# Windowed attention: values as the stationary operand, result kept with features on partitions

### What is the reference?

```python
DEPTH, HEADS, DIM_HEAD, WINDOW = 6, 16, 64, 32

def local_attention(q, k, v):            # b, h, n, d
    bq = q.reshape(b, h, nw, w, d)
    bk2, bv2 = look(bk), look(bv)        # the window before and this one: 2w keys
    sim = jnp.einsum('bhwie,bhwje->bhwij', bq, bk2) * QK_SCALE
    sim = jnp.where(mask, -jnp.finfo(sim.dtype).max, sim)
    attn = jax.nn.softmax(sim, -1)
    out = jnp.einsum('bhwij,bhwje->bhwie', attn, bv2)
    return out.reshape(b, h, n, d)

def attn_layer(x, Wqkv, qs, ksc, Wo):
    ...
    out = local_attention(q, k, v)
    out = out.transpose(0, 2, 1, 3).reshape(b, n, INNER)
    return out @ Wo
```

### Which lines change?

In `attend` the two operands change places: the values are the stationary operand (32 keys x 64 features) and the transposed probabilities stream (32 columns). The result has the 64 features of a head on partitions, the odd heads on the upper 64, and the loop goes by pairs of heads, with the key half outside and the head of the pair inside. What VectorE transposed is now copied as it is by ScalarE (`keep_out`), at other places in the order of the two engines. The output projection's weights are laid out on the host to match.

```diff
--- before.py
+++ after.py
@@ -129,7 +129,7 @@
         rs = sb("rs", [P, 2, HEADS])
         prob = sb("prob", [P, 2, HEADS, 2 * W])
         probT = sb("probT", [P, 2, 2, HP, 2, W])
-        oT = sb("oT", [P, 2, GB, 4, 2, W])
+        oT = sb("oT", [P, 2, GB, HP, W])
         xcs = sb("xcs", [P, UT])
         lv = sb("lv", [P, UT])
         rv = sb("rv", [P, UT])
@@ -479,15 +479,16 @@
                         pe.wait_ge(v_kept[g], 16 * (u // NG + 1))
                 if first == 1 and part == 0:
                     pe.wait_ge(s[f"mm_half{w}"], after(u))
-                for h in range(8 * part, 8 * part + 8):
-                    q, row, hp, r = h // 4, h % 4, h // 2, h % 2
+                for hp in range(4 * part, 4 * part + 4):
                     for half in range(2):
-                        for b in (first, first + 2):
-                            mm = pe.matmul(
-                                big[32 * row:32 * row + 32, slot, 256 * b + 64 * q:256 * b + 64 * q + 64],
-                                probT[32 * b:32 * b + 32, w, r, hp, half, :],
-                                v[g][32 * b:32 * b + 32, w + half, DH * h:DH * h + DH],
-                                start=(half == 0), stop=(half == 1), skip_group_check=True)
+                        for r in range(2):
+                            h = 2 * hp + r
+                            for b in (first, first + 2):
+                                mm = pe.matmul(
+                                    big[64 * r:64 * r + 64, slot, 256 * b + 32 * hp:256 * b + 32 * hp + 32],
+                                    v[g][32 * b:32 * b + 32, w + half, DH * h:DH * h + DH],
+                                    probT[32 * b:32 * b + 32, w, r, hp, half, :],
+                                    start=(half == 0), stop=(half == 1), skip_group_check=True)
                 if part == 1:
                     mm.then_inc(s[f"mm_half{w}" if first == 0 else f"mm_O{w}"], 1)
 
@@ -498,7 +499,7 @@
                 pe.wait_ge(s["x_ready"], after(u - 1))
                 for k in range(8):
                     mm = pe.matmul(bank_y, wo_s[:, k, :],
-                                   oT[:, :, :, k // 2, k % 2, :].rearrange("p w b i -> p (w b) i"),
+                                   oT[:, :, :, k, :].rearrange("p w b i -> p (w b) i"),
                                    start=(k == 0), stop=(k == 7), skip_group_check=True)
                 mm.then_inc(s["mm_Y"], 1)
 
@@ -786,6 +787,12 @@
                     act.wait_ge(v_kept[g], 16 * (u // NG + 1))
                 act.activation(v[g][:, 1 + w, :], big[:, slot, :], ACT.Copy).then_inc(s[f"cp_V{w}"], 1)
 
+            def keep_out(w, slot, u):
+                act.wait_ge(s[f"mm_O{w}"], after(u))
+                act.wait_ge(s["mm_Y"], after(u - 1))
+                act.activation(oT[:, w].rearrange("p b h i -> p (b h i)"), big[:, slot, :],
+                               ACT.Copy).then_inc(s[f"oT{w}"], 1)
+
             def exponents(w, u):
                 act.wait_ge(s[f"sub{w}"], after(u))
                 act.activation(prob[:, w], prob[:, w], ACT.Exp, scale=16.0).then_inc(s[f"exp{w}"], 1)
@@ -817,6 +824,8 @@
                     norms("Q1", b)
                 if a is not None:
                     squares("K0", 2, a)
+                if t is not None:
+                    keep_out(1, 0, t)
                 if b is not None:
                     keep_q(1, 0, b)
                 if a is not None:
@@ -835,6 +844,9 @@
                     keep_k(0, 1, a)
                     squares("Q1", 0, a)
                     keep_q(0, 1, a)
+                if b is not None:
+                    keep_out(0, 2, b)
+                if a is not None:
                     norms("K1", a)
                 if t is not None:
                     load_set(GELU_SET)
@@ -994,11 +1006,6 @@
                 dve.transpose(probT[:, w].rearrange("p r h q i -> p (r h q i)"),
                               prob[:, w].rearrange("p h j -> p (h j)")).then_inc(s[f"probT{w}"], 1)
 
-            def turn_out(w, slot, u):
-                dve.wait_ge(s[f"mm_O{w}"], after(u))
-                dve.wait_ge(s["mm_Y"], after(u - 1))
-                dve.transpose(oT[:, w].rearrange("p b q e i -> p (b q e i)"), big[:, slot, :]).then_inc(s[f"oT{w}"], 1)
-
             def residual1(u):
                 dve.wait_ge(s["mm_Y"], after(u))
                 dve.wait_ge(s["mm_xc"], after(u - 1))
@@ -1033,8 +1040,6 @@
 
             for i in range(N + 2):
                 a, b, t = stages(i)
-                if t is not None:
-                    turn_out(1, 0, t)
                 if a is not None:
                     rope("K0", 2, a)
                     sums("K0", a)
@@ -1063,8 +1068,6 @@
                     rope("Q1", 0, a)
                 if t is not None:
                     gated(0, t)
-                if b is not None:
-                    turn_out(0, 2, b)
                 if a is not None:
                     row_max(0, 1, a)
                 if t is not None:
@@ -1164,7 +1167,7 @@
     a = {n: np.asarray(t) for n, t in locals().items() if n not in ("bacc", "run_bass_kernel_spmd")}
     f = np.float32
 
-    wo = a["L0_ffn_Wo"].reshape(L, 4, 4, 2, 32, D).transpose(0, 2, 4, 1, 3, 5).reshape(L, P, 8 * D)
+    wo = a["L0_ffn_Wo"].reshape(L, HP, P, D).transpose(0, 2, 1, 3).reshape(L, P, HP * D)
     w2 = np.zeros((L, P, 3, D), f)
     b1 = np.zeros((L, P, 6), f)
     for k, (f0, fn) in enumerate(FB):
```

### What does the profiler show before the change?

One profiled execution on the slowest core, in us unless ns is written; L12 is line 12 of the kernel. 1 busy time (PEld: TensorE's weight loads), 2 busy tenths in 40 slices (PEclk: granted clock), 3 DMA queues, 4 the chain that ended last, 5 costly groups with the idle time before them and its releaser, 6 DMA issues.

```text
span 2263.8 us, 97293 instructions
## 1 busy us (share of the span) xinstructions
PE 2158.7 (95%) x43488; PEld 1422.5 (63%) x43621; DVE 1627.1 (72%) x2715; ACT 957.5 (42%) x1608; POOL 1207.3 (53%) x1337
## 2 busy tenths in 40 slices
PE   4899999999999999999999999999999889999997
PEld 2566666666666666666666666666666655545454
DVE  4888888888888888888878888888888522423233
ACT  1454555545454554545454545455454311110110
POOL 3766676766666676767666676667777300000000
PEclk8999999999999999999999999999999868996988
DMA  2001011010110001110111010111001000000000
GB/s 101 31 22 40 31 59 50 31 40 22 68 44 37 31 31 59 40 41 32 40 49 49 32 40 22 59 40 50 31 31 40 31 1 1 1 6 5 1 5 5
DMA packets 22504, 76.39 MB, mean 34 GB/s; under 512 B 3537, under 2 KB 5074, under 8 KB 21842
## 3 DMA queue, kind: packets, MB, share of 16 engines
q1 hardware_dynamic: 22098, 70.30, 8.3%
HBM read 18.91 MB, written 1.05 MB: 9 GB/s over the span
## 4 chain that ended last, share of the span: by engine, by line
PE 90%; DVE 5%; issue 3%; ACT 2%; POOL 1%; SPq 0%; DMA 0%; DVEq 0%; POOLq 0%
PE big L435 24%; PE big L486 16%; PE big L444 8%; PE low L500 7%; PE low L540 7%; PE big L687 7%; PE big L463 7%; PE big L692 4%; PE low L550 3%; PE big L457 2%; ACT gates L858 1%; PE low L515 1%; DVE hist L1114 1%; PE low L509 1%; DVE new_part L1112 1%
## 5 line engine op out<-in xcount | busy, mean ns | idle before, releaser
L435 PE MATMUL big<-wqkv_s,x 128*128 128x512 f32 x1152 | 570.8, 626 | 13.5 <-issue 7.2
L328 POOL TENSOR_TENSOR rot<-rot 128x1024 f32<-128x1024 f32 x192 | 453.2, 2360 | 215.3 <-DVE rot L961 215.3
L486 PEld LDWEIGHTS big<-v,probT 32*32 32x32 f32 x24576 | 330.0, 104 | 137.7 <-issue 133.2
L486 PE MATMUL big<-v,probT 32*32 32x64 f32 x24576 | 394.9, 220 | 12.0 <-issue 8.4
L347 POOL TENSOR_TENSOR rot<-rot,rn 128x1024 f32<-128x1024 f32 x192 | 365.1, 1902 | 11.3
L435 PEld LDWEIGHTS big<-wqkv_s,x 128*128 128x128 f32 x1152 | 203.4, 193 | 203.7 <-issue 176.0
L960 DVE TENSOR_TENSOR rot<-big,tab 128x1024 f32<-128x1024 f32 x192 | 232.3, 1210 | 95.4 <-ACT sq L755 81.7
L755 ACT ACTIVATE sq<-big 128x1024 f32<-128x1024 f32 x192 | 196.4, 1023 | 240.2 <-PE big L435 240.2
L687 PEld LDWEIGHTS big<-hist,cellh 128*128 128x128 f32 x1024 | 160.1, 216 | 134.5 <-DVE hist L1114 127.0
L1111 DVE SCALAR_TENSOR_TENSOR kept_part<-gates,hist 128x8 f32<-128x8 f32 x256 | 42.9, 167 | 277.6 <-ACT gates L858 271.3
L353 POOL TENSOR_TENSOR prob<-prob,rs 128x1024 f32<-128x1024 f32 x96 | 182.5, 1901 | 105.0 <-DVE rs L989 104.9
(11 more groups left out here) (121 smaller groups left out, 2728.6 us busy)
## 6 DMA issues: line engine op xcount, KB each, us to landing
kT<-kT SPq DMA_DIRECT2D x48, 512.0 KB, 3.1
v<-v SPq DMA_DIRECT2D x48, 512.0 KB, 2.9
wqkv_s<-wk SPq DMA_DIRECT2D x6, 512.0 KB, 4.5
wqkv_s<-wq SPq DMA_DIRECT2D x6, 512.0 KB, 3.6
wqkv_s<-wv SPq DMA_DIRECT2D x6, 512.0 KB, 3.5
wo_s<-wo SPq DMA_DIRECT2D x6, 512.0 KB, 3.5
w_s<-w SPq DMA_DIRECT2D x6, 341.0 KB, 3.0
w_s<-w SPq DMA_DIRECT2D x6, 192.0 KB, 2.5
```

Of the source, the lines that this page charges most:

```text
L328: pool.tensor_tensor(rot[:, buf, :], rot[:, buf, :], rot2[:, buf, :], ALU.add).then_inc(s["add_" + name], 1)
L435: mm = pe.matmul(big[:, slot, 512 * half:512 * half + 512], x[:, g, 2 * c + w].rearrange("p b i -> p (b i)"), wqkv_s[:, INNER * k + 512 * ...
L486: mm = pe.matmul(big[32 * row:32 * row + 32, slot, 256 * b + 64 * q:256 * b + 64 * q + 64], probT[32 * b:32 * b + 32, w, r, hp, half, :], ...
```

### What were the times without the change?

| | |
|---|---|
| time, median of 3 (lowest, highest) | 2256.29 us (2251.85, 2269.4) |
| the profiled execution: time, span | 2265.57 us, 2263.8 us |
| PE busy | 2158.7 us (95%), 43488 instructions |
| PEld busy | 1422.5 us (63%) |
| DVE busy | 1627.1 us (72%) |
| ACT busy | 957.5 us (42%) |
| POOL busy | 1207.3 us (53%) |
| granted TensorE clock, mean | 0.958 of full |

### Faster or slower?

The edit cost 2.3% of the run time.

| | before | after |
|---|---|---|
| time, median (lowest, highest) | 2256.92 us (2251.85, 2269.4) | 2312.37 us (2296.08, 2325.71) |
| the profiled execution: time, span | 2265.57 us, 2263.8 us | 2325.71 us, 2323.9 us |
| PE busy | 2158.7 us | 2220.8 us |
| PEld busy | 1422.5 us | 1499.4 us |
| DVE busy | 1627.1 us | 1516.0 us |

Each column is of four runs. The changed kernel is slower: 1.0234 times the time of before (95% interval 1.0153 to 1.0315), 55 us by the medians. Its four runs are 30 us apart, and their mean granted clock goes with it: 0.966 in the run of 2296.08 us, 0.952 in that of 2325.71 us.

What follows compares the result with a forecast made beforehand. The prediction took TensorE to bound the kernel wherever the change acts. Shorter attention pieces gave 19 us and shorter waits 2 us, together 21 us, so 2235 us, range 2185 to 2350.

Steps and rivals of the forecast that it cites:

- TensorE bounds the kernel: Wherever the change acts, TensorE is the limit; attention products are 16% of the chain of waits, 361 us.
- Copies for transposes save TensorE's wait: Attention result, two per unit: ScalarE copies ready 0.23 us sooner than VectorE transposes, worth at most 11 us, probably 3.
- The second copy delays the first GELU: ScalarE in each unit: GELU about a microsecond later, hidden part still just in time for the third widening product.
- Rotation over four tiles instead of two: Attention products: four distinct tiles before reuse shorten each of 384 pieces by 0.05 us, 19 us in all.
- If issue sets the rate: Attention products: if issue and rotation set the pace, a piece falls by 0.05 us despite 64 loaded columns.
- The rival: Attention products: doubled load columns lengthen a piece by perhaps 0.25 us, 96 us in all; slower by over 1%: 0.37.

### Why was the prediction wrong?

The forecast was 2235 us, faster by 1%, and the kernel took 2312.37 us, slower by 2.3% (1.5 to 3.2%).

**The main cause: the 64-column weight loads set the rate of the attention products.** With the loads cut back to 32 columns, and order, number of tiles in rotation and streamed columns left as changed, a piece (one stretch of 32 attention products) fell from 1.063 to 0.683 us and the kernel to 2184.8 us. With the streamed columns doubled instead, it grew by 0.027 us only. The lengths of a piece in the trace (medians), every one with the same number of instructions:

| weights loaded | columns streamed | tiles in rotation | a piece | |
|---|---|---|---|---|
| 32 | 64 | 2 | 0.942 us | the kernel before |
| 32 | 64 | 4 | 0.874 us | before, new loop order |
| 32 | 64 | 8 | 0.785 us | before, groups of four heads |
| 32 | 32 | 4 | 0.683 us | changed, loads halved |
| 64 | 32 | 2 | 1.083 us | changed, old loop order |
| 64 | 32 | 4 | 1.063 us | the changed kernel |
| 64 | 64 | 4 | 1.090 us | changed, streaming doubled |

A load half as wide also makes the tile half as wide; a fixed cost of the wider tile, apart from its load, isn't excluded. There are 384 pieces, all on the chain that ends the kernel: 384 x (1.063 - 0.942) = 46 us. The period of one unit at full clock says the same, 36.81 us after and 35.84 us before, 48 x 0.97 = 47 us. The medians are 55 us apart; the remaining 8 us is within the spread of the runs, 30 us for the changed kernel, which goes with the granted clock. In the two profiled executions the six layers, from 88 us on, took 1776 us against 1717 us, at a mean clock of 0.98 against 0.99, and what follows them 459 and 458 us. One hundredth of the clock over 1776 us is some 18 us as a rough estimate, enough for what the pieces leave of these 59 us. Why the clock was lower was not looked for.

Point by point:

- *TensorE bounds the kernel, and what the change does to the products decides.* Right. The page after has only the attention line with a larger share of the chain, 18% for 16%, and its matmuls grew by 54.5 us, more than those of any other line.
- *Copies for transposes save TensorE's wait, about 2 us (3 us in one sentence of the prediction, 2 us in its sum).* Right: the wait for them went from 14.5 to 12.1 us in the whole run. With the copies on VectorE instead of ScalarE the changed kernel still took 2306.28 us, so the move between engines is worth nothing that can be measured. VectorE lost 111 us of busy time (1627.1 to 1516.0 us), and the kernel was no faster for it.
- *The second copy delays the first GELU, but the third widening product, which waits for the hidden part made from it, isn't held up.* Right: the GELU waited behind the copy, and the hidden part was ready at 1040.75 us, 0.2 us before TensorE began that product.
- *Rotation over four tiles instead of two shortens a piece by 0.05 us.* Right for the operands of before: the new loop order alone gave 0.942 to 0.874 us and a kernel of 2237.04 us, within 2 us of the time forecast for the whole change. That the size came out so near is partly luck, as the prediction had guessed it as a third of a difference between two lines. Wrong for the changed kernel, where the same rotation was worth 0.020 us (1.083 to 1.063 us), since the wide loads set the rate there.
- *If issue sets the rate, wider loads cost nothing.* This is the step that failed. I had read from the pieces (64 loads and 64 matmuls in 0.94 and 0.79 us) that issue and the reuse of tiles were the limit, and priced twice the columns of every load at zero. At four tiles, the swap of operands (32 loaded and 64 streamed columns to 64 and 32) took a piece from 0.874 to 1.063 us: plus 0.189 us where I had zero, against the 0.068 us of rotation, which I had got nearly right. The sum of the two is the plus 0.121 us that was measured. Taken in the other order, the swap at two tiles costs 0.141 us (0.942 to 1.083) and the rotation then gives 0.020 us back.
- *The rival: weight loads set the rate, 0.25 us a piece, 2350 us.* The right mechanism, and it had been put second. It was oversized because it left the gain of the rotation out of its sum and took the doubled load too high: 0.19 less 0.07, not 0.25.

What the profile before already held: the width of a load shows in its time. These are weight loads of the kernel before (projections, transposes of keys and queries, attention products), and in the last line those of the attention products after the change (count: shortest/median/longest in ns; the attention lines are of 300 to 1700 us):
```profile
L435 PEld LDWEIGHTS big<-wqkv_s,x x1152: 186/190/338, 31.0 to 1760.1; 128*128 128x128 f32 x192
L444 PEld LDWEIGHTS big<-id_f,rot x1536: 137/141/231, 46.6 to 1777.9; 128*128 128x128 f32 x192
L486 PEld LDWEIGHTS big<-v,probT x19648: 101/104/173, 302.0 to 1699.1; 32*32 32x32 f32 x199
L487 PEld LDWEIGHTS big<-probT,v x18944: 127/133/227, 308.6 to 1688.9; 32*64 32x64 f32 x200
```
A load of 32 columns had 104 ns in the median, one of 128 columns 190 or 141 ns, and 24576 of the narrow ones stood in a line that makes 16% of the chain. The change lengthened each to 133 ns.

The Trainium skill ("TensorE: Matmul & The Clock Gate", section "LDWEIGHTS (loading the stationary operand)") puts the time of a load at its columns divided by 1.2, in ns, which makes 27 ns for 32 more. The growth of the shortest load in the trace, 101 to 127 ns, agrees. From 32 to 128 columns this would be 80 ns. The shortest load of the projections, 186 ns, is 85 ns longer and agrees too, but that of the transposes, 137 ns, is only 36 ns longer, so here the columns alone don't give the time. Nor does the rule give a whole load as the trace shows it: 27 ns for 32 columns, where the shortest took 101 ns.

The longer times don't add up over all loads either: 64 times 27 ns would be 1.7 us, and the piece grew by 0.19 us for the swap. In the trace of the changed kernel loads of 133 ns start 7 and 38 ns apart, so they overlap.

The loads came through at about 58 ns for every four wide ones. These are the gaps in ns between the starts of successive matmuls in the second half of a piece (from the medians over 371 pieces):
```
changed kernel (64 loaded, 4 tiles)       6  7  7 38   6  7  7 38   7  6  7 38   7  7  6 39
changed, old loop order (2 tiles)         6 27  7 18   7 26  7 18   7 27  6 19   6 27  7 18
```
In both orders four matmuls take 58 ns, and so do four loads; only their grouping differs. Whether that is the path of the load data, the weight buffers of the tiles, or the two row groups (blocks of 32 rows of the array) that a piece uses, as it takes two of the four sequences at a time, was not separated: a rotation over all four row groups wasn't tried.

### What carries over to other kernels?

When small products on a tiled array swap weights and moving operand, count the columns of both. Here each product needs its own load, so the operand with fewer columns belonged in the weights, and the streaming that the swap saved was hidden behind the longer loads. Try the loop order by itself: the half of the keys outside and four heads inside, with the operands left as they were, made the kernel 1.7% faster (1.1 to 2.2%). And an engine that is hardly on the chain gave nothing back, even when 111 us of its work were taken away.

### What did the runs show of the hardware?

- Streamed columns were nearly free behind wide loads (0.027 us on a piece of 1.063 us for twice as many) and not behind narrow ones (0.683 to 0.874 us, again 32 to 64 columns on four tiles).
- Products on more different tiles in turn run closer together: 0.942, 0.874 and 0.785 us a piece for two, four and eight tiles, at narrow loads (32 columns, 64 streamed). Two products that add to the same result also stand two, four and eight products apart in these orders, so whether the tile or the result is what has to wait was not separated. The Trainium skill ("TensorEngine Tiling (Array Packing)", section "Key Properties") says that different tiles can load and multiply in parallel; these three times are in line with it.
- ScalarE's copy of 128x1024 elements out of PSUM took 1.02 us where VectorE's 32x32 transpose of as many took 1.25 us and VectorE's plain copy 1.22 us. ScalarE's copy of half the partitions (64x1024) took 1.01 us.
